# A mixed patch-embedding, attention and expert kernel: expert weight loads and their combination moved to other steps, start-up loads to other queues

## What was changed

The step tables get other entries, so that the loads, additions and combinations of the experts stand at other distances from each other. The transfers of `tokb`, `w_qkv` and `b_qkv` are issued by ScalarE instead of GpSimd; the small vectors and `b2` are loaded in the prologue instead of in steps 0 and 3; `load_hA(2)` stands ahead of `spread_heads(0)` and waits for the filler rows too; `choice_bias` moves from step 1 to the prologue; four items of the patch rounds move by one round. `PRE_V` grows by 2, and waits on `s_dummy` follow the moved `b2` load.

```diff
-        FAST_AT = {2 * e - 1: e for e in range(1, E)}
-        HEBB_UP_AT = {2 * e: e for e in range(1, E)}
-        HEBB_DOWN_AT = {2 * e + 1: e for e in range(1, E)}
-        SLOW_UP_AT = {2 * e: e for e in range(1, E)}
-        SLOW_DOWN_AT = {2 * e: e for e in range(1, E)}
-        UP_AT = {2 * e + 1: e for e in range(E)}
+        FAST_AT = {0: 1, 1: 2, 2: 3, 5: 4, 8: 5, 11: 6, 14: 7}
+        HEBB_UP_AT = {1: 1, 2: 2, 3: 3, 6: 4, 9: 5, 12: 6, 15: 7}
+        HEBB_DOWN_AT = {1: 1, 3: 2, 4: 3, 7: 4, 10: 5, 13: 6, 16: 7}
+        SLOW_UP_AT = {0: 1, 2: 2, 4: 3, 7: 4, 10: 5, 12: 6, 14: 7}
+        SLOW_DOWN_AT = {0: 1, 2: 2, 5: 3, 8: 4, 11: 5, 13: 6, 15: 7}
+        UP_AT = {0: 0, 2: 1, 4: 2, 6: 3, 9: 4, 12: 5, 14: 6, 16: 7}
-        DOWN_AT = {2 * e + 2: e for e in range(E)}
+        DOWN_AT = {0: 0, 2: 1, 4: 2, 7: 3, 10: 4, 13: 5, 15: 6, 17: 7}
...
# SyncE, prologue
+            sp.dma_start(fe_in[:, 0:E], energy...).then_inc(s_sm, 16)      # and fatigue, m_gate1, m_gate2, empty
...
             load_slow(0, slice(0, 2), slow_up_in)
             load_slow(0, slice(2, 3), slow_down_in)
+            sp.dma_start(b2_bc[:], b2...).then_inc(s_b2, 16)
+            sp.wait_ge(s_sm, 16 * small_loads)
+            sp.dma_start(h_dram[N:N + 8, :], empty[0:8, 0:C]).then_inc(s_hd, 16)
...
             def load_hA(b):
-                if b in (2, B - 1):
-                    sp.wait_ge(s_hd, 16 * (B + 2 if b == 2 else B + 3))
+                if b == 2:
+                    sp.wait_ge(s_hd, 16 * (B + 3))
...
# SyncE, step
-                if on(a2) and a2 > 2:
+                if on(a2) and a2 >= 2:
                     load_hA(a2)
...
-                if a2 == 2:
-                    load_hA(a2)
-                    load_small()
                 if s == 1:
                     fill_rows()
-                if s == 3:
-                    sp.dma_start(b2_bc[:], b2...).then_inc(s_dummy, 16)
...
# ScalarE, prologue, ahead of the first split_patches
+            act.wait_ge(s_x[0], 16)
+            sc.dma_start(tokb, tok_b...).then_inc(s_tb, 16)
+            ... four loads of wqk_in, one of wv_in (s_wq), four of bqk (s_sm)
...
# GpSimd, prologue
-            pool.wait_ge(s_x[0], 16)
-            pool.dma_start(tokb, tok_b...).then_inc(s_tb, 16)
-            ... four loads of wqk_in, one of wv_in (s_wq), later four of bqk (s_bq)
```

More of the change, by code:

```diff
@@ L236, in build_program @@
         s_x = sems("s_x", 3)
-        s_tb, s_bq, patch_xa, patch_xv = (sem(n) for n in ("s_tb", "s_bq", "patch_xa", "patch_xv"))
+        s_tb, s_b2, patch_xa, patch_xv = (sem(n) for n in ("s_tb", "s_b2", "patch_xa", "patch_xv"))
         patch_tr, patch_ta, patch_tv, patch_mm, emb_ok = (sem(n) for n in (
@@ L367, in build_program @@
         b1_in = small[0:E * HC, 592:720]
-        small_loads = 5
+        small_loads = 9
         PRE_SS = 2
@@ L374, in build_program @@
         PRE_LO = (PRE_WR + 2, PRE_WR + 4)
-        PRE_V = PRE_LO[1] + 1
+        PRE_V = PRE_LO[1] + 3
         PRE_STAGE, PRE_T, PRE_G = 9, 5, 3
@@ L394, in _ @@
             hd3 = h_dram[0:N, :].rearrange("(b t) c -> b t c", t=T)
+            sp.dma_start(fe_in[:, 0:E], energy.rearrange("(a n) -> a n", a=1).to_broadcast([HT, E])).then_inc(s_sm, 16)
+            sp.dma_start(fe_in[:, E:2 * E], fatigue.rearrange("(a n) -> a n", a=1).to_broadcast([HT, E])).then_inc(s_sm, 16)
             for b in range(2):
@@ L408, in _ @@
             load_fast(0)
+            sp.dma_start(mg[:, 0, :], m_gate1.rearrange("(a n) -> a n", a=1).to_broadcast([128, E])).then_inc(s_sm, 16)
+            sp.dma_start(mg[:, 1, :], m_gate2.rearrange("(a n) -> a n", a=1).to_broadcast([128, E])).then_inc(s_sm, 16)
+            sp.dma_start(empty[:], empty_slots).then_inc(s_sm, 16)
+            sp.dma_start(hd3[:, 0, :], cls[0].to_broadcast([B, C])).then_inc(s_hd, 16)
             for w in range(GRID):
@@ L414, in _ @@
                 if w == 1:
-                    sp.dma_start(hd3[:, 0, :], cls[0].to_broadcast([B, C])).then_inc(s_hd, 16)
                     sp.dma_start(hd3[:, 1 + NPATCH:T, :], txt).then_inc(s_hd, 16)
@@ L422, in _ @@
             load_slow(0, slice(2, 3), slow_down_in)
[L423 to L429, removed]
+            sp.dma_start(b2_bc[:], b2.rearrange("(a e) n -> a (e n)", a=1).to_broadcast([128, E * C]).rearrange(
+                "p (e n) -> p e n", e=E)).then_inc(s_b2, 16)
+            sp.wait_ge(s_sm, 16 * small_loads)
+            sp.dma_start(h_dram[N:N + 8, :], empty[0:8, 0:C]).then_inc(s_hd, 16)
             def fill_rows():
-                sp.wait_ge(s_sm, 16 * small_loads)
-                sp.dma_start(h_dram[N:N + 8, :], empty[0:8, 0:C]).then_inc(s_hd, 16)
                 sp.dma_start(slots_dram[E * CAP:SPARE, :].rearrange("(k p) c -> p k c", p=128),
@@ L500, in load_weights @@
                         sp.wait_ge(t_pre, PRE_T)
-                        sp.wait_ge(v_pre, PRE_V + 3)
+                        sp.wait_ge(v_pre, PRE_V)
                         sp.wait_ge(g_pre, PRE_G)
@@ L519, in step @@
                     spread_heads(f)
-                if a2 == 2:
-                    load_hA(a2)
-                    load_small()
                 if s == 1:
                     fill_rows()
-                if s == 3:
-                    sp.dma_start(b2_bc[:], b2.rearrange("(a e) n -> a (e n)", a=1).to_broadcast([128, E * C]).rearrange(
-                        "p (e n) -> p e n", e=E)).then_inc(s_dummy, 16)
                 if on(g):
@@ L606, in _ @@
                 last.then_inc(patch_mm, 1)
-                if w == 1:
+                if w == 0:
                     pe.wait_ge(v_pre, PRE_EMBN)
                     tr(pX[0:DR, 448:448 + E], em_in, ident[0:E, 0:E]).then_inc(t_pre, 1)
-                if w == 3:
+                if w == 2:
                     pe.wait_ge(v_pre, PRE_NT)
@@ L912, in _ @@
             sc.dma_start(b1_in, b1.rearrange("e (k p) -> (e k) p", p=128)).then_inc(s_rw, 16)
+            act.wait_ge(s_x[0], 16)
+            sc.dma_start(tokb, tok_b.rearrange("(a n) -> a n", a=1).to_broadcast([NTOK, C])).then_inc(s_tb, 16)
+            for qk in range(2):
+                for pp in range(2):
+                    src = w_qkv[(2 * qk + pp) * 96:(2 * qk + pp + 1) * 96, :].rearrange("(i x) c -> x i c", i=3)
+                    sc.dma_start(wqk_in[64 * qk + pp:64 * qk + 64:2, :, 0:C], src).then_inc(s_wq, 16)
+            sc.dma_start(wv_in[:, :, 0:C], w_qkv[2 * C:3 * C, :].rearrange("(g p) c -> p g c", p=96)).then_inc(s_wq, 16)
+            for qk in range(2):
+                for pp in range(2):
+                    src = b_qkv[(2 * qk + pp) * 96:(2 * qk + pp + 1) * 96].rearrange("(i x a) -> x i a", i=3, a=1)
+                    sc.dma_start(bqk[64 * qk + pp:64 * qk + 64:2].unsqueeze(2), src,
+                                 allow_slow_non_contiguous=True).then_inc(s_sm, 16)
             def split_patches(w):
@@ L929, in _ @@
                     split_patches(w + 2)
-                if w == 4:
+                if w == 3:
                     act.wait_ge(s_wq, 16 * 5)
@@ L1185, in _ @@
                     assert pre[0] == PRE_NT
-                if w == 2:
+                if w == 3:
                     dve.wait_ge(s_wo, 16 * 4)
@@ L1199, in _ @@
                         v.tensor_tensor(ones, ones, wo_sum[:, eh, :].unsqueeze(2), ALU.add).then_inc(wo_bias, 1)
-                if w == 6:
+                if w == 5:
                     dve.wait_ge(t_pre, 2)
@@ L1214, in _ @@
                 assert pre[0] == PRE_LO[rnd]
-            dve.wait_ge(s_bq, 16 * 4)
-            p(v.tensor_scalar(bqk[0:64, :], bqk[0:64, :], SCALE, None, ALU.mult))
+            dve.wait_ge(s_sm, 16 * small_loads)
+            v.tensor_scalar(bqk[0:64, :], bqk[0:64, :], SCALE, None, ALU.mult)
+            pw(v.tensor_scalar(fe_in, fe_in, 0.1, None, ALU.mult))
+            pw(v.tensor_tensor(fe_in[:, 0:E], fe_in[:, 0:E], fe_in[:, E:2 * E], ALU.subtract))
+            pw(v.tensor_copy(bias_e[:], fe_in[:, 0:E].unsqueeze(1).to_broadcast([HT, 4, E])))
             assert pre[0] == PRE_V, pre[0]
@@ L1243, in combine_up_wait @@
                 dve.wait_ge(slow_up_in, 32 * e + 32)
+                if e == 0:
+                    dve.wait_ge(s_b2, 16)
             def combine_down(e):
@@ L1251, in _ @@
             o_blocks = o_tr.rearrange("p (b x) -> p b x", x=32)
[L1253 to L1258, removed]
             def attended(b, i):
@@ L1482, in step @@
                             dve.wait_ge(tab_ok, 1)
-                            dve.wait_ge(s_dummy, 16 * 3)
                         stage_up(u - 3, u - 3)
@@ L1531, in step @@
                         lists_soon(u - 9)
-                    if s == 1 and u == 8:
-                        choice_bias()
                     e = UP_AT.get(s)
@@ L1694, in scatters @@
                     if kp == 1:
-                        pool.wait_ge(s_dummy, 16 * 3)
+                        pool.wait_ge(s_dummy, 16 * 2)
                     pool.wait_ge(slot_cp, 2 * kp)
```

(2 more changed lines are left out.)

## The program it belongs to

```python
h = concat([cls, patches @ W + b, txt])          # 16 x 178 x 192
h = h + attention(layernorm(h))                  # 12 heads, softmax(q k^T + 1) v, w_out
x = layernorm(h)
logits = x @ router_w.T + biases(x) + 0.1 * energy - 0.1 * fatigue
g, idx = top_k(logits, 2); gates = softmax(g)
for e in range(8):
    W1 = w_fast1[e] + m_gate1[e] * w_slow1[e] + h_fast1[e]      # 192 x 768
    W2 = w_fast2[e] + m_gate2[e] * w_slow2[e] + h_fast2[e]      # 768 x 192
    y = square(relu(x @ W1 + b1[e])) @ W2 + b2[e]
    acc += gates_full[:, e] * y
out = h + acc
```

## Baseline

| | before |
|---|---|
| time, median of 3 runs (lowest to highest) | 701.59 us (698.76 to 709.83) |
| the profiled execution: its time, its span | 698.85 us, 697.0 us |
| PE, DVE, ACT, POOL busy | 596.8, 414.7, 303.8, 293.4 us |
| mean granted TensorE clock | 0.871 of full |
| DMA | 73.26 MB, mean 105 GB/s |

### One profiled run, no edit

How to read it: one execution, slowest core, us unless ns; L and a number is a source line. 1 busy time by engine, 2 the same in 40 slices (tenths; PEclk the granted TensorE clock), 3 DMA queues, 4 the chain that set the end, 5 groups by cost and what they waited for, 6 DMA issues and landing times.

```text
span 697.0 us, 15149 instructions
## 1 busy us (share of the span) xinstructions
PE 596.8 (86%) x4492; PEld 494.8 (71%) x4493; DVE 414.7 (59%) x1200; ACT 303.8 (44%) x964; POOL 293.4 (42%) x400
## 2 busy tenths in 40 slices
PE   4944996997959989889898899997899999999991
PEld 4843864765736666566675567997789999999991
DVE  6431673676748749477485864656855655555550
ACT  1311163353535536355363545544454555445550
POOL 9130110243264654736537353476553333334432
PEclk9785698597798869689598968999999999999997
DMA  9574469666377756767468321232243323322221
GB/s 221 152 159 109 127 156 212 131 147 157 89 168 152 169 127 149 176 142 163 123 127 192 59 62 43 44 57 48 49 97 58 43 40 45 45 40 40 45 24 17
DMA packets 74889, 73.26 MB, mean 105 GB/s; under 512 B 16682, under 2 KB 63686, under 8 KB 74790
## 3 DMA queue, kind: packets, MB, share of 16 engines
q1 hardware_dynamic: 48664, 51.99, 28.7%
q0 software_dynamic: 25888, 20.19, 19.4%
q10 hardware_dynamic: 276, 0.34, 0.2%
HBM read 44.72 MB, written 15.95 MB: 87 GB/s over the span
## 4 chain that ended last, share of the span: by engine, by line
PE 32%; DMA 29%; issue 10%; DVE 7%; SPq 7%; another core or an unknown queue 4%; ACT 4%; POOL 4%; POOLq 1%; DVEq 0%; ACTq 0%
DMA out_rows<-probs,gate_row 19%; PE pQ L725 4%; PE pQ L847 4%; PE pV L656 4%; DMA qpack<-mT 4%; SPq L473 3%; PE pS L693 3%; DMA experts<-in_L_ffn_h_fast 3%; DMA experts<-in_L_tok_W 2%; PE pT L707 2%; PE pT L605 2%; PE pS L836 2%; PE pS L831 2%; DVE mx L1459 2%
## 5 line engine op out<-in xcount | busy, mean ns | idle before, releaser
L1007 ACT ACTIVATE probs<-pT 89x356 f32<-89x356 f32 x192 | 88.6, 463 | 168.5 <-PE pT L707 128.9
L1808 POOL DMA_INDIRECT out_rows<-probs,gate_row x52 | 88.7, 1705 | 139.4 <-DVE probs L1565 64.6
L1459 DVE TENSOR_REDUCE mx<-pS 89x2 f32<-89x356 f32 x192 | 95.6, 520 | 62.3 <-PE pS L693 27.2
L847 PE MATMUL pQ<-experts,vboth 128*128 x624 | 111.1, 327 | 1.7 <-DVE vboth L1560 1.7
L693 PE MATMUL pS<-kdiag,qpack 96*89 96x356 f32 x192 | 76.0, 400 | 31.6 <-DVE mx L1459 16.1
L847 PEld LDWEIGHTS pQ<-experts,vboth 128*128 128x128 f32 x624 | 100.3, 190 | 3.2 <-issue 2.7
L1556 DVE TENSOR_TENSOR vboth<-stage_s 128x384 f32<-128x384 f32 x104 | 57.6, 558 | 50.2 <-ACT stage_s L1074 45.6
L725 PE MATMUL pQ<-probs,vboth 89*32 89x178 f32 x512 | 66.3, 381 | 14.7 <-ACT probs L1007 14.7
L1688 POOL DMA_INDIRECT slots<-slot_rows,rowi x64 | 65.6, 1024 | 23.7 <-issue 21.3
L707 PE MATMUL pT<-qpack,kdiag 98*89 98x178 f32 x384 | 72.2, 281 | 3.6 <-DMA qpack<-mT 1.9
L707 PEld LDWEIGHTS pT<-qpack,kdiag 98*89 98x89 f32 x384 | 61.8, 179 | 11.2 <-ACT probs L1007 3.3
(11 more groups left out here) (276 smaller groups left out, 1254.7 us busy)
## 6 DMA issues: line engine op xcount, KB each, us to landing
xs<-slots SPq DMA_DIRECT2D x52, 97.0 KB
experts<-in_L_ffn_w_fast SPq DMA_DIRECT2D x8, 576.0 KB
experts<-in_L_ffn_h_fast POOLq DMA_DIRECT2D x8, 576.0 KB, 11.3
stage_s<-in_L_ffn_w_slow SPq DMA_DIRECT2D x8, 576.0 KB
qpack<-qk_hi SPq DMA_DIRECT2D x32, 133.5 KB
kdiag<-qk_hi SPq DMA_DIRECT2D x64, 66.8 KB
experts<-in_L_ffn_w_fast SPq DMA_DIRECT2D x8, 384.0 KB
experts<-in_L_ffn_h_fast POOLq DMA_DIRECT2D x8, 384.0 KB
```

The lines of the kernel that those rows point to most:

```text
L847: last = mm(pQ[:, 0:C], hid[par][:, k * 128:(k + 1) * 128], experts[:, bass.ds(ew, 1), c0:c0 + C].rearrange("p a w -> p (a w)"), start=(k ...
L1007: sc.activation(probs[:, u % UR].rearrange("p h t -> p (h t)"), pT[u % 2][0:HT, 0:2 * T], ACT.Exp).then_inc(ex_ok[u % UR], 1)
L1459: v.tensor_reduce(mx[:, :, pp, a], pS[u % 2][0:HT, 0:2 * T].rearrange("p (h t) -> p h t", h=2), AX.X, ALU.max).then_inc(mx_ok[u % UR], 1)
L1808: g.indirect_dma_start(out, bass.IndirectOffsetOnAxis(ap=gate_row[r][:, 1:2].bitcast(U32), axis=0), ygate[r % 2], None, compute_op=ALU.add ...
```

## A guess before measuring

It took matmuls to bound the kernel in the steps, with VectorE stalling everything once per expert on h_fast additions. Sum: 701.6 - 25 (stalls) - 9 (clock) - 7 (b2) + 4 (ScalarE) + 7 (crowding) = 672 us, range 654 to 692.

## Measured

The edit cost 2.4% of the run time.

| | before | after |
|---|---|---|
| median time | 704.23 us (10 runs, 691.49 to 710.14) | 716.82 us (10 runs, 710.0 to 723.22) |
| ratio, 95% interval | | 1.0244 (1.0174 to 1.0314) |
| the profiled execution: time, span | 698.85, 697.0 us | 720.46, 718.6 us |
| mean granted TensorE clock | 0.871 | 0.85 |

The change made the kernel slower by 2.4% (1.7 to 3.1%).

A forecast was written before the change was run, and what follows sets the result against it.

The forecast's parts named there:

- 10.2 us in two stalls and 25.4 us in five: VectorE at unit 8, once per expert: waits for that expert's h_fast addition; five of seven go, 25 us of 35.6.
- Each stall gone gives 1.8 us of clock, 9 us: Projection matmuls: twelve take 3.81 us behind a stall, 1.97 undisturbed; 1.8 us for each of five stalls, 9 us gained.
- 7 us by taking b2 from in front of an mT transfer of 9.14 us: mT transfer behind the b2 load: took 9.14 us in place of about 2; moving b2 gains 7 us.
- 4 us for ScalarE's issues in the prologue: Prologue: ScalarE issues nine or ten transfers ahead of the first patch split; slack covers part, 4 us lost.
- 7 us for the crowded first steps: Steps 0 to 3: loads of experts 1 to 3 crowd the queue, SyncE waits for expert 1's addition; 7 us lost.
- The strongest way to the other side: First steps wait 8 to 10 us each, stalls move to score matmuls of steps 1 to 4; 696 us.

The follow-up runs named there:

- the store apart: Kernel after the change, but the filler rows' store counts on its own semaphore, so load_hA(2) does not wait for it; 711.05 us, ratio 1.017.

## Looking back

### Why the prediction was wrong

The forecast was 672 us, a gain of 30; measured were 716.82 us, 12.6 us more than the median of before, and 2.4% more by the ratio.

**The main cause of the slowdown** is what stands in SyncE's queue ahead of the attention of the first images, in two parts. First, the token rows of image 2 are loaded ahead of the heads of image 0, and wait until the store of eight filler rows has landed, which stands behind the slow weights and the newly moved b2: the first scores start at 78.5 us in place of 67.7. Second, the new tables put the loads and additions of experts 1 to 3 into steps 0 to 3: from the mT transfer of step 1 to that of step 3 takes 47.1 us in place of 31.4. Four kernels separate the two parts (ratio to the kernel before): with both parts 1.0244 (1.0174 to 1.0314); with only the tables put back 1.0198 (1.0139 to 1.0257); with only the store's wait and the b2 load put back 1.0156 (1.0085 to 1.0228); with all of them put back 1.0041 (0.9981 to 1.0101). So together they are the slowdown, 2.0 of the 2.4%. Their shares are less sure: the wait and b2 are 0.9 or 1.6%, the tables, net of what they gain, 0.5 or 1.2%, by which two kernels one compares, and the intervals are 0.6 to 0.7% to either side. Within the first part the time does not show b2 by itself: with only the wait taken out the ratio was 1.0170, with b2 put back as well 1.0156.

Step by step:

- *"10.2 us in two stalls and 25.4 us in five" are waits for the h_fast additions, of which five of seven go, 25 us.* This is the step that failed most. The profile puts only the 10.2 us down to the additions. The 25.4 us are stamped "remote", and the forecast gave them to the additions because a combination stands just behind them. But VectorE takes its instructions in order, and each of these waits ends at a score maximum ahead of the combination (208.00 and 209.54 us in step 7), so VectorE had not come to it yet. In the kernel after, step 11 has no combination at all, and the stall there was 6.2 us; it stayed in steps 7, 9, 13 and 15 as well, at 3.1 to 6.6 us. In the kernel before the stalls end 1.5 to 1.8 us behind the last of eight indirect writes of GpSimd; with that row split in two they were gone. But the additions lie underneath: then VectorE waited 23.3 us for them. Either cure alone gains little in those steps: 157.0 us from step 6 to step 13 became 151.7 with the new tables and 156.8 with the row split.
- *Each stall gone gives 1.8 us of clock, 9 us.* This goes with the stalls that did go. The price itself was read from two groups of twelve projection matmuls, 3.81 us "behind a stall" and 1.97 us "undisturbed". The second is not undisturbed: it starts at 385.52 us, 1.2 us behind the fifth stall (3.2 us), at full clock. So the four longer stalls ran into half clock (3.6 to 3.9 us for the group) and the fifth did not. For expert 2 stall and clock together show: 26.7 us between steps 5 and 6 became 17.5, 9.2 us less, where the forecast allowed 6.8 us for one stall. A part of that is chance: the kernel with the row of writes split, the same as before up to there, took 18.7 us. From step 4 to step 6 the four kernels with the new tables took 34.6 to 36.2 us and the four with the old ones 40.7 to 45.3 us, so the gain is real, at 4.6 us or more. It came once, not five times.
- *7 us by taking b2 from in front of an mT transfer of 9.14 us.* That transfer took 4.90 us after, 4.2 us less, and not all of it is b2's: with b2 still in front it took 9.14, 8.66 and 6.09 us in three kernels with the old tables, and with the new tables and the store apart 6.76 us behind b2 and 3.77 us without. The load itself was not free: in the prologue its issue held SyncE for 4.8 us, and the filler store stood behind it.
- *4 us for ScalarE's issues in the prologue.* It was 0.2 us: the first statistics start at 47.6 in place of 47.4 us.
- *7 us for the crowded first steps.* It was 15.7 us from step 1 to step 3, and 13.4 us ahead of step 1, of which 5.4 us went with the tables put back. The forecast named the crowding, and SyncE's wait for the addition of expert 1, and sized them by the mean DMA share. That share does not hold the price. In the chain after it lies in the order of one queue: the additions took 18.0 us, the issue of three slow loads 8.9 us, and the heads of image 3 stood behind both. The wait for the filler store was in the diff and not in the sum at all.
- The strongest way to the other side was put at 41 us of gain against some 35 us of loss, 696 us. The loss had that size in the profiled executions (13.4, 15.7 and 5.9 us), in part by luck, as the 5.9 us are not in the first steps; the gain was 14.5 us.

The half clock in steps 2 and 3 (granted 0.50 from 114 to 144 us, TensorE busy all the time) looked like a cause and is a companion. With 58 filler matmuls in place of 22 ahead of step 2 the clock was 1.00 from 98 to 114 us and 0.66 from 114 to 144 us, and the stretch from step 1 to step 3 took 47.5 us in place of 47.1, the time 716.62 us.

Two things stay open. The loss from step 13 to 16 was 5.9 us in the kernel after, 0.6, 3.3 and 3.7 us in the three other kernels with the new tables, and 6.5 us in the one with the old tables and the row of writes split; no run isolates it, and it may be no effect of the change. And that new tables and a split row of writes together would free the odd steps is a guess from the two kernels that had one of them each; it was not tried.

### What to carry to other kernels

Ahead of moving a load earlier, list what its queue holds between the new place and the next transfer that the critical path wants, in order, with the time each one's issue takes; a mean DMA share of 60 to 90% says nothing about it. A small store whose semaphore gates a load is as late as the bulk transfer ahead of it. A stall takes its cause from its releaser, not from the instruction behind it: look for a step in which the supposed cause is missing, and see whether the stall is missing too, and expect a second wait under the first. And ahead of giving a stretch of two traces a cause, look how far it moves between executions of the same instructions: here up to 8.0 us.

### What the runs showed of the hardware

- SyncE is held by the issue itself when much is queued: one transfer took 4.8 to 6.0 us to issue behind three slow loads (b2, or the 6 KB store in its place), and three slow loads took 8.9 us behind the fast load of another expert, where they took 1.7 us at 108.03 us in the kernel with the tables put back.
- VectorE, ScalarE and TensorE stood still together while GpSimd issued a row of eight indirect writes (VectorE for 3.1 to 6.6 us, ten times in the two kernels), and not while it issued rows of four. In step 9 of the kernel after VectorE and TensorE worked for a while between two writes of the row. Which of the three is held first, and by what, no run here shows.
- TensorE stayed at the half clock level for 42 us (102 to 144 us) in which its rows show it busy all the time; in the kernel before it rose after 13 us of such a stretch (124 to 137 us).
